# A graph network with a mixture of experts: buffers moved into the space of Wu, and Wu's lower rows loaded in the second attention

### What does this kernel compute?

```python
def gnn(x, edge_index, norm_g, norm_b, W1, a_src1, a_dst1, b1, W2, a_src2, a_dst2, b2, Wu, bu):
    x_norm = layer_norm(x, norm_g, norm_b)
    out1 = gat_conv(x_norm, src, dst, W1, a_src1, a_dst1, b1, 4, 192, 1250)
    out2 = gat_conv(out1, src, dst, W2, a_src2, a_dst2, b2, 2, 96, 1250)     # [1250, 192]
    return concatenate([x, out2], -1) @ Wu + bu                              # Wu [768 + 192, 768]

def ffn(x):
    idx, w = route(x, router_w, router_b, corr_bias)        # sigmoid scores, 4 of 16 experts
    c = (one_hot(idx, 16) * w[..., None]).sum(1)
    h = silu(einsum('th,ehi->tei', x, gWg) + gbg) * (einsum('th,ehi->tei', x, gWu) + gbu)
    moe_out = einsum('te,teh->th', c, einsum('tei,eih->teh', h, gWd) + gbd)
    return moe_out + (silu(x @ sWg + sbg) * (x @ sWu + sbu)) @ sWd + sbd

x = x + gnn(layernorm(x), ...)
x = x + ffn(layernorm(x), ...)
```

### What was edited?

`wu`, which lay in the stack of the graph's tiles, now lives until the network ends. The network's two `x_row` tiles, two of its three `raw` tiles and its two `y` tiles are no longer tiles of their own but columns of `wu`: `y` at columns 0 to 1535, `x_row` at 1536 to 3071, `raw` at 3072 to 4607. The part of `wu` that `x_row` takes is not used by W2 and its vectors, so Wu's lower rows and bu are loaded into it at the start of the second attention, with a semaphore of their own. In the network TensorE waits for that semaphore (48) first, and for the router's three transfers only before it routes the first tile.

```diff
@@ attention, sync engine
                 if layer == 2:
                     sp.dma_start(bias_row[:, :], a[f"b{layer}"].partition_broadcast(P)).then_inc(bias_in, 16)
+                    low, rest = keep["x_row"], H2 * C2 - P
+                    for rows, source in ((low[0], a["Wu"][D:D + P, :]),
+                                         (low[1][0:rest, :], a["Wu"][D + P:D + P + rest, :]),
+                                         (low[1][rest:rest + 1, :], a["bu"].rearrange("(o d) -> o d", o=1))):
+                        sp.dma_start(rows, source).then_inc(keep["low_loaded"], 16)
@@ network, tiles
-        raw = [sb(f"raw{q}", [P, D]) for q in range(RAWS)]
+        wu = keep["wu"]
+        raw = [wu[:, (4 + q) * D:(5 + q) * D] for q in range(2)] + [sb(f"raw{q}", [P, D])[:, :] for q in range(2, RAWS)]
...
-        x_row = [sb(f"x_row{b}", [P, D]) for b in range(2)]
+        x_row = keep["x_row"]
...
-        y = [sb(f"y{b}", [P, D]) for b in range(2)]
-
-        wu_a, wu_b = x_row[0][:, :], x_row[1][0:REST + 1, :]
+        y = [wu[:, b * D:(b + 1) * D] for b in range(2)]
+
+        wu_a, wu_b = x_row[0], x_row[1][0:REST + 1, :]
@@ network, sync engine
-                sp.dma_start(wu_a, a["Wu"][D:D + P, :]).then_inc(loaded, 16)
-                sp.dma_start(x_row[1][0:REST, :], a["Wu"][D + P:D + N2, :]).then_inc(loaded, 16)
-                sp.dma_start(x_row[1][REST:REST + 1, :], a["bu"].rearrange("(o d) -> o d", o=1)).then_inc(loaded, 16)
                 sp.dma_start(router[:, :, :], a["router_w"].rearrange("(k p) e -> p k e", p=P))\
                     .then_inc(loaded, 16)
@@ network, tensor engine
-                pe.wait_ge(loaded, 96)
+                pe.wait_ge(keep["low_loaded"], 48)
                 pe.wait_ge(bias_row_set, 2)
...
                 def route(t):
+                    if t == 0:
+                        pe.wait_ge(loaded, 48)
                     pe.wait_ge(xh_t_out, t + 1)
@@ network, vector engine
-                            dve.wait_ge(loaded, 96)
+                            dve.wait_ge(loaded, 48)
@@ program
             held(tokens, "h2", [P, T, H2 * (C2 + 2)])
+            held(tokens, "wu", [P, KD * D])
+            keep["low_loaded"] = tokens.enter_context(nc.semaphore("low_loaded"))
+            keep["x_row"] = [keep["wu"][:, (2 + b) * D:(3 + b) * D] for b in range(2)]
...
-                held(graph, "wu", [P, KD * D])
```

More of the change, by code:

```diff
@@ L1060, in network @@
         SPREADS = len(spread)
-        gathered = [raw[q][:, :] for q in range(RAWS)]
+        gathered = [raw[q] for q in range(RAWS)]
         late = gathered + spread[2:] + [y[b][:, :] for b in range(2)]
@@ L1271, in cut_pieces @@
                     for q in range(PIECES):
-                        r, hi = raw[q % RAWS][:, :], w_hi[:, b, q * D:(q + 1) * D]
+                        r, hi = raw[q % RAWS], w_hi[:, b, q * D:(q + 1) * D]
                         nc.gpsimd.tensor_scalar(hi, r, 1.0, 1.0, ALU.mult, ALU.mult).then_inc(hi_cut, 1)
```

### Where does the old version spend its time?

How to read it: one execution, slowest core, us unless ns; L and a number is a source line. 1 busy time by engine, 2 the same in 40 slices (tenths; PEclk the granted TensorE clock), 3 DMA queues, 4 the chain that set the end, 5 groups by cost and what they waited for, 6 DMA issues and landing times. The chain is left out here.

```text
span 1587.1 us, 23986 instructions
## 1 busy us (share of the span) xinstructions
PE 1277.6 (81%) x6922; PEld 1129.4 (71%) x6923; DVE 941.2 (59%) x1759; ACT 448.7 (28%) x795; POOL 620.8 (39%) x532
## 2 busy tenths in 40 slices
PE   2688889949998348788687999387889999999980
PEld 1244445649998347568687999387889999999980
DVE  8977778868884769554566444143444444444445
ACT  8555550046662048121011111011111111111110
POOL 4212110000000000480001766589888781665885
PEclk8599999979999759888899999699999999999995
DMA  7045550021000010583123985666766663554558
GB/s 257 1 170 224 206 196 0 1 87 33 33 0 1 3 67 1 183 288 136 66 90 133 399 312 190 236 225 211 217 214 228 214 217 116 181 178 155 182 160 316
DMA packets 102917, 243.21 MB, mean 153 GB/s; under 512 B 12827, under 2 KB 48147, under 8 KB 102100
## 3 DMA queue, kind: packets, MB, share of 16 engines
q1 hardware_dynamic: 57796, 104.20, 20.6%
q10 hardware_dynamic: 38672, 106.97, 18.6%
q0 software_dynamic: 6400, 31.46, 5.7%
HBM read 156.80 MB, written 85.78 MB: 153 GB/s over the span
## 5 line engine op out<-in xcount | busy, mean ns | idle before, releaser
L1289 POOL TENSOR_TENSOR w_lo<-raw,w_hi 128x768 fp32r<-128x768 f32 x162 | 298.9, 1845 | 178.7 <-PE banks L1447 97.0
L1447 PE MATMUL banks<-w_hi,x_hi 128*128 (+1 forms) x828 | 298.3, 360 | 50.7 <-POOL w_lo L1289 50.7
L1447 PE MATMUL banks<-w_lo,x_hi 128*128 (+1 forms) x828 | 285.1, 344 | 0.0
L1447 PE MATMUL banks<-w_hi,x_lo 128*128 (+1 forms) x828 | 284.8, 344 | 0.0
L1577 ACT CAST x_hi<-banks 128x384 fp32r<-128x384 f32 x140 | 67.1, 480 | 687.4 <-PE banks L1434 210.6
L728 PE MATMUL ps_o<-h,weights 128*128 x1200 | 189.5, 320 | 49.6 <-DVE weights L807 44.2
L728 PEld LDWEIGHTS ps_o<-h,weights 128*128 128x128 f32 x1200 | 185.0, 198 | 54.1 <-issue 54.1
L1447 PEld LDWEIGHTS banks<-w_hi,x_hi 128*128 128x128 f32 x828 | 162.4, 196 | 52.3 <-issue 52.3
L1447 PEld LDWEIGHTS banks<-w_lo,x_hi 128*128 128x128 f32 x828 | 162.5, 196 | 0.0
L1447 PEld LDWEIGHTS banks<-w_hi,x_lo 128*128 128x128 f32 x828 | 161.4, 195 | 0.0
L1243 POOL MEMSET inner<- 1x128 f32 x2 | 0.3, 198 | 402.7 <-POOLq L625 402.7
(11 more groups left out here) (224 smaller groups left out, 2030.5 us busy)
## 6 DMA issues: line engine op xcount, KB each, us to landing
list_dram<-h ACTq DMA_DIRECT2D x5, 4608.0 KB, 13.5
x_row<-list_dram ACTq DMA_DIRECT2D x52, 384.0 KB, 3.7
raw<-in_gWg SPq DMA_DIRECT2D x96, 192.0 KB, 2.6
raw<-in_gWu SPq DMA_DIRECT2D x96, 192.0 KB, 3.3
raw<-in_gWd SPq DMA_DIRECT2D x48, 384.0 KB, 3.2
y_dram<-y ACTq DMA_DIRECT2D x48, 384.0 KB, 2.9
y_dram<-h ACTq DMA_DIRECT2D x5, 1536.0 KB, 16.9
z_t<-shift_dram SPq DMA_DIRECT2D x6, 1280.0 KB, 6.4
```

The costliest lines, as they stand in the source:

```text
L1289: nc.gpsimd.tensor_tensor(w_lo[:, b, q * D:(q + 1) * D], r, hi.bitcast(F32), ALU.subtract).then_inc(piece_cut, 1)
L1447: last = nc.tensor.matmul(ps[:, 0:I], rows[b][:, k, :], piece(buffer, w, k, which * I, I), start=(k == 0 and m == 0), stop=(k == KD - 1 an ...
```

### How long did it take before?

| | before |
|---|---|
| median of 3 runs | 1602.66 us (1594.0 to 1603.06) |
| the profiled execution: its own time | 1588.8 us |
| the profiled execution: span | 1587.1 us |
| TensorE matmul (PE), weight load (PEld) busy | 81%, 71% |
| VectorE (DVE), ScalarE (ACT), GpSimd (POOL) busy | 59%, 28%, 39% |
| mean granted TensorE clock | 0.904 of full speed |

### Faster or slower?

Run time stayed within half a per cent, down by 0.45%.

The changed kernel takes 1591.6 us (median of 9 runs, 1588.79 to 1598.34) against 1601.53 us before (9 runs, 1594.0 to 1605.96). The ratio is 0.9955 with a 95% interval of 0.9937 to 0.9973: 7.2 us faster, and between 4.3 and 10.1.

A forecast was written before the change was run, and what follows sets the result against it. Where the change acts, the prediction took the kernel to be bound by a wait on transfers. The earlier first transpose gave minus 4.5 us (0.3%), all else nothing; it forecast 1597 us, range 1586 to 1604, without stating a starting time.

The forecast's parts named there:

- the seam: Between second attention and network: TensorE's first transpose waits for the last of six transfers, after 8.04 us without work.
- The size, 4.5 us: At the network's start: TensorE waits only for two memsets and starts near 645.2 us, about 4.5 us earlier.
- every other term: Moved transfers in the second attention, earlier weights during routing, and moved buffers: each was claimed to change nothing.
- the moved transfers cost nothing in the second attention: At the second attention's start, VectorE has more than 23 us of its own work before the queue's next errand: no cost.
- earlier weights give nothing there: In routing: weights come about 1.4 us earlier, but six pieces are cut by 674.91 us, routing runs until 704.06: no gain.
- new addresses might make the long expert stage slower: Expert stage: addresses and earlier start worsen transfers or TensorE's clock; 1% is some 7 us, about 1606 us; chance 0.05.
- The time, 1597 us: Whole kernel: predicted time 1597 us, range 1586 to 1604, with chance 0.87 of lying within 1%.
- the forecast shift: Whole kernel: the predicted change in time, minus 4.5 us or 0.3%, smaller than the scatter of the runs before.
- the sum: Whole kernel: all terms together, minus 4.5 us or 0.3%, all of it from the earlier first transpose.

The follow-up runs named there:

- a second comparison: The whole change, unedited, timed again against the kernel before: 1590.34 us against 1597.19, ratio 0.9961 (0.9945 to 0.9976).
- the first part alone: The changed kernel, but the first transpose also waits for the router's three transfers; ratio to the kernel before 0.9986 (0.9965 to 1.0006).

### Why was the prediction right in its mechanism, and where it was off?

The main cause of the measured outcome is that TensorE's first transpose in the network no longer waits for transfers. It starts 0.5 us after the block's first memset in place of 5.1, and the stage up to the load of the shared expert's rows takes 58.0 us (two traces: 58.00 and 58.07) in place of 63.1 (three traces with the old start: 62.82, 63.62 and 62.99). These 5.1 us are 0.32% of the time and lie inside both measured intervals, 0.24% to 0.55% in a second comparison and 0.27% to 0.63% in the first.

- **That the seam is bound by a wait on transfers, and that everything behind hangs on it:** right. With the first transpose held back by 8.7 us, the stage ended 8.7 us later and the kernel was slower than before, 1602.81 us against 1595.77, by more than the stage accounts for.
- **The size, 4.5 us, with every other term at nothing:** the first transpose moved by 4.6 us (5.13 to 0.49). The stage as a whole gained 5.1. The other 0.5 us lie in the first tile's product with Wu's lower rows, 4.8 us on average before and 4.2 after: it took 4.20, 5.06 and 5.06 us in the traces with the old start and 4.54 and 3.94 in those of the change, while TensorE's granted clock over it was 0.67, 0.56, 0.56, 0.62 and 0.71. Apart from this product and the wait ahead of the first transpose, the stage took 52.9 to 53.6 us in all seven traces. That the earlier start makes the product quicker isn't shown: with the start held back by 8.7 us it was quickest, 3.86 us at 0.73. The timed differences, 7.2 and 6.2 us, are larger still, but their intervals reach down to 4.3 and 3.8.
- **That the moved transfers cost nothing in the second attention:** right. They are issued within 2 us, 35 us ahead of the queue's next errand, and from the bias row's issue at that block's start to the network's first memset it took 113.97 and 113.67 us against 113.42 and 113.65.
- **That earlier weights give nothing there:** nothing spoke against it, though it wasn't tried by itself. Sixth cut and last routing product kept their order, with 26 us between them.
- **That new addresses might make the long expert stage slower:** they didn't. With the buffers in their new places but the loads back where they were, the ratio was 0.9992 (0.9973 to 1.0010).
- **The time, 1597 us:** too high by 5.4, with 1591.6 measured, but inside its range of 1586 to 1604, and the change lies within 1%, which had the chance 0.87. The prediction does not work 1597 out; it only says before it that the timed runs lay 9 us apart and that the profiled one was quicker, at 1588.8 us. With the forecast shift added back it stands for 1601.5 us before, and the kernel before then had a median of 1601.53: the level was met, and what fell short is the sum, 4.5 us against 9.9 between the medians, or 7.2 by the ratio. The stage accounts for 5.1 of that, and the rest was not traced. That the level was met so closely is luck: medians of the same kernel before were 1601.53, 1595.77 and 1597.19 us on different occasions. An absolute time could not be said to better than some 5 us, and only a comparison made side by side shows the 0.4%.

Which part of the change earned it: fewer transfers in front of the last one moved the first transpose by 1.4 us, and the wait for the router's weights, put off until the first routing product, by 3.2. With the first part alone the stage took 60.66 us and the kernel 1595.47 us, a ratio of 0.9986 (0.9965 to 1.0006); so of the 5.1 us of the stage some 2.5 came with the first part and 2.6 with the second. No idle time of TensorE on the router's transfers shows up behind the put-off wait.

The 5.13 us of before were 2.47 us until the last of six transfers was issued (644.62 to 647.09) and 2.66 from its issue to the transpose. That second part is latency: an 8 KB broadcast (128 rows of 16 fp32) let the first transpose go 2.61 to 2.70 us after its issue in four traces (649.46 to 652.07, 649.78 to 652.48). The Trainium skill, "DMA: Bandwidth & Descriptors", section "Rules for kernel authors", advises to issue a transfer early, compute, and wait on its semaphore late, so that the fixed cost overlaps. The trace agrees: the first transpose comes 4.6 us earlier with every byte still moved.

### What carries over to other kernels?

Where one semaphore counts several transfers, its waiter pays for the last of them; give what is needed first its own semaphore, and put each wait in front of the instruction that needs the data. Memory that a later stage reuses can also be filled in the earlier one, if it is idle there; the reuse itself cost nothing here, and gave nothing either. For a gain of a few microseconds in a run of 1600, compare stretches between marks in several traces, and not the spans of two executions.

### What was not expected of the hardware?

- One core, the same instructions, and yet executions of one kernel lay between 1587.14 and 1601.47 us (27 runs of before). The stretch behind the routing alone took 879.66 to 888.07 us in seven traces. Between the changed kernel and before, a lead of 7.2 us at the end of the routing had turned into a lag of 0.5 us at the last store of the experts' results; a second trace of the change shows that this was chance.
- Weights landed 3.1 to 3.5 us (gate) and 3.7 to 4.1 us (up) after their issue in the two slots within the space of Wu, and 2.4 and 2.5 us in the third, in each of the five traces with the new places. That looks like an effect of the place and is none: sorted by turn, the same loads of the kernel before took 3.1 to 3.2 and 3.7 to 3.9 us in the first two slots and 2.4 and 2.5 in the third, in both of its traces. The medians of 2.6 to 2.7 and 3.3 to 3.4 that its views give are over all three. What makes the third turn quicker wasn't tried.
- After 3.4 us of idle time TensorE's first transposes took 0.27 to 0.30 us in one trace of the change and 0.42 to 0.45 us in the other; after 8 us they took 0.42 to 0.48 in all three traces. The busy times by window of the first of these traces (stretch, its length, busy time of TensorE matmul and weight load, VectorE, ScalarE and GpSimd with counts, granted clock, DMA share, GB/s):

```profile
639.60:644.00 4.40, 0.98 (x5) 0.75 (x6) 2.34 (x10) 0.81 (x5) 1.71 (x10) 0.98 0.11 11
644.00:648.00 4.00, 4.00 (x8) 2.03 (x8) 0.00 (x0) 1.22 (x1) 0.99 (x4) 0.60 0.56 141
```

The quick transposes ran while 0.98 was granted, 2.4 GHz; in the 4 us behind them it was 0.60, for the most part the lower level of 1.2 GHz, with TensorE busy throughout. In that trace the shorter idle time had not spared the stage the slow stretch, only moved it behind the transposes. The first tile's product behind them followed the clock in all seven traces: 5.06 us at 0.56 (twice), 4.54 at 0.62, 4.20 at 0.67, 4.05 at 0.70, 3.94 at 0.71 and 3.86 at 0.73.
